# First pass of a graph network: two of 25 gathered columns picked by TensorE, pick codes made at the head, running sums copied by ScalarE

## The diff under test

Pass 0 gathers 23 columns; columns 22 and 23 are picked by TensorE (16 matmuls a chunk) into the free columns of the PSUM bank that also holds the turned attributes, and VectorE selects from it and sums. Their b2 part is added by a matmul with a row of ones. The one-hots of the picks are made by ScalarE from codes that SyncE spreads; the codes are made and turned ahead of the first table, no longer after pass 0. ScalarE, no longer VectorE, copies pass 0's running sums to the buffer that is stored.

```diff
-    PK = [0, 11, 11, 3, 5]
-    NPK = max(PK)
+    PK = [2, 11, 11, 3, 5]
+    MORE = [0, 0, 0, 0, 0]
+    NPK = max(PK) + max(MORE)
+
+    PICK0 = 22
+
+    def picked(l, s):
+
+        return PK[l] + (MORE[s] if l in (1, 2) else 0)
+
+    def first_pick(l):
+
+        return (PICK0, CH - NPK, CH - NPK, CH - PK[3], CH - PK[4])[l]
+
     BK, JR = 4, NJ // 4
     JC = C * JR
-    PW = [0, C, C, C, C + 1]
+    PW = [C, C, C, C, C + 1]
...
+        rows0 = wide[:, 2000:2000 + S * PK[0] * P // 2].bitcast(F16).rearrange("p (s n) -> p s n", s=S)
+        poneh0 = hot[:, 0:BK * PK[0] * P].rearrange("p (m n) -> p m n", m=BK)
+        pdist0 = deep[:, 0:BK * PK[0] * P // 2].bitcast(BF16).rearrange("p (m n) -> p m n", m=BK)
+        pick_ps = PS[:, 6, 512 - JC:512]
+        chosen0 = tabo[:, 8 * HID:8 * HID + JC].rearrange("p (c r) -> p c r", r=JR)
...
+                if l == 0:
+                    sp.wait_ge(rows_used, it * S + (s + 1))
+                    c0 = (PICK0 - (CH - NPK)) * P
+                    sp.dma_start(rows0[:, s, :], code_dram[bass.ds(it * S + s, 1), c0:c0 + PK[0] * P]
+                                 .rearrange("a n -> (a n)").partition_broadcast(P)).then_inc(rows_in[s], 16)
+                    return
...
+            flip(1)
             for l in range(5):
-                if l in (1, 3, 4):
+                if l in (3, 4):
                     flip(l)
...
-                    if l and s:
+                    if s:
                         spread_rows(l, 0, s - 1)
...
+                        first = first_pick(l)
-                        for j in range(CH - PK[l]):
+                        for j in [j for j in range(CH) if not first <= j < first + picked(l, s)]:
...
+            flip(1)
+            pe.wait_ge(flip_sb, len(flip_rounds(1)))
             pe.wait_ge(ev["w_staged"], 1)
...
+                def pick(s, u):
+
+                    if u == 0:
+                        pe.wait_ge(poneh_ready, it * S + (s + 1))
+                    pe.wait_ge(pick0_free, it * (S * PK[0]) + (PK[0] * s + u + 1))
+                    for m in range(BK):
+                        for k in range(2):
+                            last = pe.matmul(pick_ps, poneh0[0:NQ, m, u * P:u * P + P], tparts[0:NQ, k, m * JC:m * JC + JC],
+                                             start=m == 0 and k == 0, stop=m == BK - 1 and k == 1)
+                    last.then_inc(pick0, 1)
...
                     if s == 0:
                         pe.wait_ge(term_ready, it * S + 1)
+                        pe.wait_ge(pick0_free, it * (S * PK[0]) + 1)
                         turn_attributes(s)
...
+                            pe.wait_ge(pick0_free, it * (S * PK[0]) + (PK[0] * s + PK[0] + 1))
                             turn_attributes(s + 1)
                         mats_wait(0, NG0 * s, it, k)
                         for u in range(n):
                             b = 2 * (k % 2) + u // 2
-                            last = pe.matmul(PS[:, b, (u % 2) * CC:(u % 2) * CC + CC], hsb[:, k % 2, u * P:u * P + P],
-                                             w0b_sb[:, :], start=True, stop=True)
+                            o = PS[:, b, (u % 2) * CC:(u % 2) * CC + CC]
+                            by_pick = PICK0 <= k + 8 * u < PICK0 + PK[0]
+                            last = pe.matmul(o, hsb[:, k % 2, u * P:u * P + P], w0b_sb[:, :], start=True, stop=not by_pick)
+                            if by_pick:
+                                last = pe.matmul(o, ones_row[0:1, :], b2row[0:1, :], start=False, stop=True)
                         last.then_inc(mats, 1)
+                        if k in (2, 3):
+                            pick(s, k - 2)
...
+            def running_out(l, it, s):
+
+                act.wait_ge(scanned, it * S + (NCH * MATS.index(l) + s + 1))
+                act.wait_ge(stored[(2, 3, 0, 1, 4)[s]], it * 16 + 16 * (IT * l + 1 + (s in (2, 3))))
+                act.copy(msgv(s, l), accv(s, l)[:, 1:CH + 1, :]).then_inc(chunks_done, 1)
...
+                        if k == 0:
+                            act.wait_ge(rows_in[s], it * 16 + 16)
+                            for m in range(BK):
+                                last = act.activation(pdist0[:, m, :], rows0[:, s, :], ACT.Abs, bias=negbank[:, m:m + 1])
+                            last.then_inc(rows_used, 1)
+                        if k == 1:
+                            act.drain()
+                            act.wait_ge(pick0, it * (S * PK[0]) + (PK[0] * s + PK[0]))
+                            act.activation(poneh0[:, :, :], pdist0[:, :, :], ACT.Relu, bias=ones_col[:, 0:1],
+                                           scale=-1.0).then_inc(poneh_ready, 1)
+                        if k == 3 and s:
+                            running_out(0, it, s - 1)
+                running_out(0, it, S - 1)
...
+            def pick_codes():
+
+                nk = NCH * NPK
+                f = Y[:, 0:nk].rearrange("p (k t) -> p k t", t=NPK)
+                g = big2[:, 0:nk].rearrange("p (k t) -> p k t", t=NPK)
+                h = big2[:, nk:2 * nk].rearrange("p (k t) -> p k t", t=NPK)
+                codes = flat_h[:, 0:nk].rearrange("p (k t) -> p k t", t=NPK)
+
+                def whole(to, of, d):
+
+                    then(dve.tensor_scalar(to, of, 1.0 / d, 0.5 / d - 0.5, ALU.mult, ALU.add))
+                    then(dve.tensor_scalar(to, to, MAGIC, None, ALU.add))
+                    then(dve.tensor_scalar(to, to, -MAGIC, None, ALU.add))
+
+                dve.wait_ge(sld, 16)
+                then(dve.tensor_copy(f, words.rearrange("p (k t) -> p k t", t=CH)[:, :, CH - NPK:CH]))
+                whole(g, f, NJ)
+                then(dve.scalar_tensor_tensor(f, g, -float(NJ), f, ALU.mult, ALU.add))
+                whole(h, f, JR)
+                then(dve.scalar_tensor_tensor(codes, h, float(P), g, ALU.mult, ALU.add))
+                dve.scalar_tensor_tensor(rsel[:, :].rearrange("p (k t) -> p k t", t=NPK), h, -float(JR), f, ALU.mult, ALU.add)
+                dve.drain()
+                dve.sem_inc(flat_ready, 1)
+
+            pick_codes()
...
+            table_parts(0)
+            dve.wait_ge(flip_st, 32)
+            dve.wait_ge(tab_st, 16)
+            for s in range(S):
+                dve.memset(gatv(s, 0)[:, PICK0:PICK0 + PK[0], C:2 * C], 0.0)
+            dve.drain()
...
-                if l >= 3:
+                if l in MATS:
...
+                    nodes_of_bank(0, it, s, iota_f[:, 0:JR])
+                    sums_free(0, it, s)
...
+                        if j in (3, 4):
+                            dve.wait_ge(pick0, it * (S * PK[0]) + (PK[0] * s + PK[0] + j - 2))
+                            dve.tensor_tensor(chosen0, pick_ps.rearrange("p (c r) -> p c r", r=JR), bc_r(sel[:, j - 3], C),
+                                              ALU.mult).then_inc(pick0_free, 1)
                         if j == 3:
                             dve.wait_ge(hist_done, it * S + (s + 1))
                             dve.tensor_tensor(ohq[:, :, :], bc_r(iota_ps[:, 0:NQ], CH), bc_c(dq[:, k], NQ), ALU.is_equal)
                             dve.tensor_tensor(ohr[:, :, :], bc_r(iota_ps[:, 0:NJ], CH), bc_c(dr[:, k], NJ),
                                               ALU.is_equal).then_inc(ohr_built, 1)
+                        if j in (3, 4):
+                            dve.drain()
+                            dve.tensor_reduce(gatv(s, 0)[:, PICK0 + j - 3, 0:C], chosen0, AXX, ALU.add)
 
                     matrices(0, it, s, 0, one_hots)
...
-                if l == 0:
-                    pick_codes()
```

More of the change, by code:

```diff
@@ L41 @@
     "order_in", "order_psum", "order_known", "sort_counts_in", "sort_tri_in", "sort_tri_psum", "sort_starts",
-    "pool_consts", "zeroed", "w_staged", "split_done", "parts1", "parts2", "parts3", "parts4", "dst_used", "same_in", "b2_o",
+    "pool_consts", "zeroed", "w_staged", "split_done", "parts0", "parts1", "parts2", "parts3", "parts4", "dst_used", "same_in", "b2_o",
     "wrel_psum", "wrel_sb", "wvec_psum", "wvec_sb", "tri_in", "tri_psum", "end_ready", "root_t", "root_vt", "root_o",
@@ L80, in build_gnn @@
     CI = [16, 0, 0, 17, 16]
-    PK = [0, 11, 11, 3, 5]
-    NPK = max(PK)
+    PK = [2, 11, 11, 3, 5]
[6 more added lines that the diff above has]
+        return (PICK0, CH - NPK, CH - NPK, CH - PK[3], CH - PK[4])[l]
     BK, JR = 4, NJ // 4
     JC = C * JR
-    PW = [0, C, C, C, C + 1]
+    PW = [C, C, C, C, C + 1]
     PCOL = [(w * JR + 1) // 2 * 2 for w in PW]
-    GRP = [(0, 3), (3, 3), (6, 3), (9, 2)]
+    GRPS = [[(0, 3), (3, 3), (6, 3), (9, 2 + more)] for more in MORE]
     RGRP = [[], [], [], [(0, 3)], [(0, 3), (3, 2)]]
     NPG = [len(g) for g in RGRP]
-    NGR = len(GRP)
+    NGR = len(GRPS[0])
     HALF = [(0, 12), (12, CH - 12)]
@@ L129, in ga_base @@
     def ga_base(l):
-        return 16 * IT * sum(CH - k for k in PK[:l])
+        return [16 * IT * sum(CH - picked(k, s) for k in range(l)) for s in range(S)]
     def hot_base(l):
```

(100 more changed lines are left out.)

## The computation

```python
h = jax.nn.relu(edge_attr @ W1 + b1)
weights = (h @ W2 + b2).reshape(-1, IN_CH, OUT_CH)
src = node_attr[edge_index[0]]
messages = jnp.einsum('ei,eio->eo', src, weights)
out = jax.ops.segment_sum(messages, edge_index[1], num_segments=n_nodes)
out = out + node_attr @ root
```

## The kernel as it stood

| | |
|---|---|
| time, median of 3 runs | 16247.18 us (16241.96 to 16248.02) |
| profiled execution, its time / its span | 16212.0 us / 16210.0 us |
| busy: PE, VectorE, ScalarE, GpSimd | 76%, 78%, 49%, 74% |
| chain of waits that ended last | GpSimd 72%, issue 24%, VectorE 2% |
| 170 to 4700 us: busy PE / VectorE / ScalarE / GpSimd | 3360.60 / 3418.29 / 1075.31 / 3387.41 us, granted clock 0.87 |
| pass 0: first product / last gather's piece in the chain | at 119.64 us / at 4024.29 us |

### Its profile

The page is one execution under the profiler, slowest core; times in us unless marked ns, Lnnn a source line. Parts: engine busy times, 40 slices in busy tenths (PEclk is TensorE's granted clock), DMA queues, the critical chain, the costliest instruction groups (busy, mean ns, idle before and its releaser), DMA issues.

```text
span 16210.0 us, 195853 instructions
## 1 busy us (share of the span) xinstructions
PE 12262.2 (76%) x61964; PEld 11060.7 (68%) x61964; DVE 12565.6 (78%) x13271; ACT 7890.1 (49%) x6941; POOL 12016.0 (74%) x12391
## 2 busy tenths in 40 slices
PE   5777777777599998699998477777777377777774
PEld 4555555555599998699998477777777366666664
DVE  6777777777577777477777588888888599999986
ACT  1111111111466665466665476767767255555552
POOL 6777777777677777677777677777777577777776
PEclk8888888888799999899999788888888677777776
DMA  1111111111111111111111111111111122222221
GB/s 35 27 28 28 28 28 28 28 27 25 34 40 40 39 40 36 30 40 39 40 39 41 35 46 47 48 46 49 46 47 48 40 60 63 63 63 59 63 63 37
DMA packets 814943, 672.46 MB, mean 41 GB/s; under 512 B 422919, under 2 KB 733495, under 8 KB 814245
## 3 DMA queue, kind: packets, MB, share of 16 engines
q1 hardware_dynamic: 418882, 541.80, 10.8%
q0 software_dynamic: 396000, 129.97, 7.2%
HBM read 504.71 MB, written 166.09 MB: 41 GB/s over the span
## 4 chain that ended last, share of the span: by engine, by line
POOL 72%; issue 24%; DVE 2%; DVEq 1%; DMA 0%; PE 0%; SPq 0%; POOLq 0%; ACT 0%; ACTq 0%
POOL deep L602 69%; POOL deep L611 3%; DVEq L1251 1%; DVE big L1246 1%; SPq L374 0%; DVEq L1004 0%; DMA wgt<-in_edge_weight 0%; DMA deep<-table,idx 0%; DVE acc L1186 0%; DMA wide<-in_edge_attr 0%; DMA deep<-running,endi 0%; DVE deep L1338 0%; POOLq L596 0%; PE PS L783 0%; POOLq L599 0%
## 5 line engine op out<-in xcount | busy, mean ns | idle before, releaser
L602 POOL DMA_INDIRECT deep<-table,idx x11875 | 11533.5, 971 | 3898.5 <-issue 3617.5
L761 PE MATMUL PS<-tparts,hot 125*128 125x400 f32 x22000 | 4140.1, 349 | 488.7 <-DVE big L1405 312.7
L761 PEld LDWEIGHTS PS<-tparts,hot 125*128 125x128 f32 x22000 | 4055.4, 191 | 573.2 <-DVE big L1405 394.4
L1246 DVE TENSOR_TENSOR big<-PS,deep 128x768 f32<-128x768 f32 (+4 forms) x2750 | 2985.4, 1086 | 1405.7 <-DMA deep<-table,idx 726.3
L819 PE MATMUL PS<-tparts,rhot 125*128 125x426 f32 (+1 forms) x8000 | 2029.4, 425 | 525.1 <-DVE big L1246 290.8
L819 PEld LDWEIGHTS PS<-tparts,rhot 125*128 125x128 f32 x8000 | 1907.8, 243 | 611.0 <-DVE big L1246 317.7
L833 PE MATMUL PS<-wx,hot 115*128 115x272 f32 x12500 | 1879.0, 310 | 548.6 <-DVE big L1246 547.4
L833 PEld LDWEIGHTS PS<-wx,hot 115*128 115x128 f32 x12500 | 1768.7, 206 | 654.2 <-DVE big L1246 650.6
L718 PE MATMUL PS<-w0b_sb,big 128*128 128x256 f32 x6250 | 1814.9, 435 | 467.2 <-DVE big L1246 429.3
L908 ACT ACTIVATE hot<-deep,ones_col 128x1536 fp32r<-128x1536 bf16 x1000 | 1444.7, 1469 | 1455.0 <-PE PS L761 1415.1
L718 PEld LDWEIGHTS PS<-w0b_sb,big 128*128 128x128 f32 x6250 | 1338.8, 221 | 968.2 <-DVE big L1246 510.5
(11 more groups left out here) (279 smaller groups left out, 9471.4 us busy)
## 6 DMA issues: line engine op xcount, KB each, us to landing
wide<-edge_types SPq DMA_DIRECT2D x250, 800.0 KB, 6.0
deep<-table,idx POOLq DMA_INDIRECT x11875
wide<-pick_codes SPq DMA_DIRECT2D x250, 352.0 KB, 3.4
running<-msg SPq DMA_DIRECT2D x250, 212.5 KB, 2.0
running<-msg SPq DMA_DIRECT2D x250, 200.0 KB, 2.0
running<-msg SPq DMA_DIRECT2D x125, 400.0 KB, 2.5
wide<-in_edge_attr SPq DMA_DIRECT2D x125, 200.0 KB
tabo<-pick_codes SPq DMA_DIRECT2D x125, 160.0 KB, 4.4
```

The costliest lines, as they stand in the source:

```text
L602: pool.indirect_dma_start(g[:, j, 0:GW[l]], None, tab_dram[l][:, :], bass.IndirectOffsetOnAxis(ap=idx[:, s, j:j + 1], axis=0)).then_inc(ga ...
L761: last = pe.matmul(o, poneh[0:NQ, m, c], tparts[0:NQ, k, m * JC:m * JC + JC], start=m == 0 and k == 0, stop=m == BK - 1 and k == 1)
L1246: dve.tensor_tensor(products(j), matv(l, j, n), xs, ALU.mult).then_inc(mats_free, 1)
```

## A guess before measuring

The prediction took VectorE and TensorE, the consumers, to bound the first edge pass at 31.1 us a chunk, above GpSimd's 29.0. It summed 16247 - 49 (pass) + 15 (codes at the head) = 16213 us, range 16030 to 16390.

## Timing with the edit

About level: a run takes 0.17% more time than it did.

The changed kernel takes 16266.21 us (median of 31 runs, 16256.02 to 16327.52), the kernel before 16248.02 us (31 runs): ratio 1.0017, 95% interval 1.0011 to 1.0023. It is 18 us slower. The prediction had 16213 us.

The account below looks back on a forecast made before the run.

Parts of the forecast that it names:

- The bound changes sides: First edge pass: with two gathers fewer GpSimd needs 29.0 us a chunk, the consumers VectorE and TensorE 31.1, so they bound it.
- the 315 us on offer: First edge pass: two gathers fewer cut GpSimd from 31.5 to 29.0 us a chunk, offering 315 us over 125 chunks.
- The work of a chunk without the turn's end: First edge pass, consumers: 28.0 us a chunk today, plus 1.7 for VectorE and 0.4 for TensorE, about 30.1 us.
- TensorE's slow stretches: First edge pass: TensorE's slow restarts after the gather wait were to go away, leaving its net addition at 0.4 us a chunk.
- The turn's end: ScalarE finishes each turn's fifth chunk before turning the next attributes: about 5 us per five chunks, 1.0 a chunk, now in line.
- The forecast for the pass: First edge pass: 31.1 us a chunk, consumer-bound, saving 0.4 x 125 = 49 us of the 315.
- each loop turn restarts colder: First edge pass, part of the slower case: with picks at 349 ns it gives 32.4 us a chunk and 16375 us.
- its way to the other side: Strongest slower case: picks at 349 ns and colder turn restarts, 32.4 us a chunk, 16375 us; chance of slower 0.38.
- the 349 ns a pick matmul: TensorE's picks in the slower case: they run at the 349 ns of single matmuls, where the point forecast took 0.19 us.
- The head: Ahead of the first gather: the codes, ten operations on 1375 elements at up to 1.5 us, add 15 us.
- within 0.2%: Whole kernel: outcome of a time within 0.2% of the kernel before, chance 0.16, against faster 0.46 and slower 0.38.

## Review

### Why the prediction was right and where it was wrong

**The bound changes sides: right.** The forecast was that with two gathers fewer VectorE and TensorE, not GpSimd, would set the pace of the first pass, so that most of the 315 us on offer would not come. With 23 gathers and no picks at all the pass took 301 us less than in the kernel before, so the gathers' offer is real. In the changed kernel VectorE never waits for a gather, and GpSimd waits 259.8 us in 3300 for slots.

**Main cause.** The picks were added to the side that had only 3.5 us of slack per chunk, and they filled it. With VectorE's two products and two sums taken out the kernel took 284 us less, 2.27 us per chunk, which is their whole duration; with 14 of TensorE's 16 pick matmuls taken out instead it took 139 us less. The products and sums lift a steady chunk from 27.1 to 29.5 us, above the 29.1 us at which GpSimd went with 23 gathers. On top come the loop turn's end, 1.5 us a chunk, and chunks at a lower clock, which make the average 31.6 us, hardly more than the 31.5 of before. The codes at the head, 17 us, then decide the sign.

**The work of a chunk without the turn's end: near.** The sum had 30.1 us, the 28.0 of before with 1.7 for VectorE's net work and 0.4 for TensorE's. Measured are 31.6 us on average, of which 24 waits of 7.7 us at a turn's first product make 1.5 us a chunk; 30.1 us are left. That it fits so well is in part luck, as two errors inside it cancel. VectorE's work grew by 1.3 us a chunk, from 24.5 to 25.8, not by 1.7. What TensorE adds is then the other 0.8 us, not 0.4 (a difference, not measured by itself): the picks' matmuls took 0.23 us each, not 0.19, and TensorE's slow stretches did not go away, as two chunks of one turn ran at granted clock 0.94 and 0.95 and took 30.9 and 31.6 us instead of 29.5.

**The turn's end: the step that failed, by its size.** ScalarE's copy of the fifth chunk's sums ahead of the next turn's attributes was priced at about 5 us a turn, by a stretch that took 5.9 us with TensorE at the full clock. The wait it caused took 7.7 us on average over the pass's 24 turn ends, 8.45 us in one turn of the trace. There TensorE had been idle for 6.22 us, and its next three bursts took 1.96, 3.35 and 3.20 us at a granted clock of 0.50 in the first two, where the kernel before shows the last at 1.99 at the full clock; from the copy of the attributes to the end of the first products passed 8.9 us, not 5.9. ScalarE's copy of the sums, another 1.0 us, stands ahead of that. The turn ends cost 24 x 7.7 = 185 us, where 25 x 5 = 125 us were counted: 60 us more. The forecast for the pass was -49 us (0.4 x 125 is 50) and +2.8 us was measured, 52 us apart, so this one term accounts for the whole miss; the rest came out some 8 us better, of which 5 us lie in the pass's first and last pieces, outside its 124 full chunk distances. The forecast had named "each loop turn restarts colder" as part of its way to the other side. That part came true; the 349 ns a pick matmul that it was coupled with did not.

With that one copy moved into the next turn the kernel took 16135 us, 99 us under the changed kernel and 71 under the one before: with this step done otherwise the change would have been faster. Giving the copy back to VectorE gave the same, 98 us. Both are less than the 185 us of waits that went. With the copy moved, chunks at the lower clock came in their place; with the copy given back, VectorE also had its 1.0 us a chunk to do. The Trainium skill, page "TensorE: Matmul & The Clock Gate", section "Part 1: The HAM clock gate", says that the gate's window runs freely, so that the same kernel sees a different number of slow matmuls from run to run; no two runs here were compared for it, but within one run, with the copy moved, the same 1.7 us of idle time was followed once by 0.72 and once by 1.00 of the full clock.

**The head: right.** Ten operations moved ahead of the first gather were put at 15 us; the same load starts 17.4 us later. They were beside GpSimd's 100 gathers before, where they can have cost little: the stretch from pass 0's last one-hot for the histogram to the load that opens pass 1 became only 4.4 us shorter, 172.4 us against 176.8.

**The range and the chances.** 16266 us lies inside the range of 16030 to 16390 us, but on the other side of the kernel before than the point, and the difference is clear of the noise. The result, 0.17% slower, falls into "within 0.2%", the outcome that was given least, 0.16. The forecast gain of 34 us was what a 315 us offer and some 280 us of counted losses left over, and the turn's end alone was off by 60 us: a sum like that could not tell the sign.

### What to carry to other kernels

Before an engine is relieved, read the slack of the side that takes the work: here 3.5 us per chunk, against 2.3 us of new VectorE instructions in line, 16 x 0.23 us and more of new matmuls, and a serial piece once per loop turn. An order that costs nothing while another engine has the pace (a copy ahead of the next turn's first step) becomes a cost when the pace changes sides; software-pipeline it across the loop's end in the same change (that is, do it inside the next turn). Passes 3 and 4 of this very kernel already place it so. A piece that is now in line restarts an engine that has been idle, so price it by rows at the low clock: here 1.96 + 3.35 + 3.20 us for three bursts, the last of them 1.99 at the full clock.

### What was not expected of the hardware

- With the copy of the running sums moved into the next turn, the same 1.7 us of TensorE idle time, after the same work, was followed by granted clock 0.72 in one chunk and 1.00 in another, which is 31.2 against 29.5 us for the chunk. Taking a wait of 7.7 us out of a turn gave back only 4.6 us of it, 158.2 to 153.6 us, as more chunks then met the lower clock. With the copy given back to VectorE, which has 1.0 us more to do in every chunk, a turn took 153.6 us as well; why the two agree stays open.
- With 25 gathers as before and nothing picked, a gather came every 1.269 us instead of 1.260, 20 us over the pass. A small load per chunk was new beside them; the link was not shown.
